# One barrier between the stages of a decoder kernel, instead of two

### What is the reference?

```python
x = x + L0_attn(layernorm(x))           # 16 heads of 64, ALiBi, causal, 2 null keys
x = x + L0_xattn(layernorm(x), ctx)     # 8 heads, 77 context rows
x = x + L0_ffn(layernorm(x))            # 160 experts, top 8, silu
x = x + L1_attn(layernorm(x))           # 16 heads of 8, causal
x = x + L1_xattn(ctx, ctx, layernorm(x), mask)
x = x + L1_ffn(layernorm(x))            # 8 experts, top 2, clipped swiglu
```

### What does the change do?

The second barrier is left out, except behind the last stage. So that the next stage may start while the semaphores of the last one are still being cleared, a stage takes its semaphores from a list of the numbers that were free before the clear: two stages in a row share none. The clear is now GpSimd's first work behind the block's barrier, ahead of its program of the next stage. All five blocks in the source (one of them is used by two stages) are opened with `no_gpsimd_drain=True`.

```diff
     def __init__(self, nc, ctx, dram, out):
...
-        self.sems = []
+        self.sems, self.fresh = [], list(nc.free_semaphores)
...
     def sem(self, name):
-        self.sems.append(self.nc.alloc_semaphore(name=name))
+        self.sems.append(self.nc.alloc_semaphore(name=name, num=self.fresh.pop(0)))
         return self.sems[-1]
 
-    def end_stage(self):
-
+    def end_stage(self, last):
+
+        self.fresh = list(self.nc.free_semaphores)
         self.nc.clear_and_free_semaphores(self.sems)
-        self.nc.all_engine_barrier()
+        if last:
+            self.nc.all_engine_barrier()
         self.sems = []
...
-        with nc.Block() as block:
+        with nc.Block(no_gpsimd_drain=True) as block:
...
         for stage in STAGES:
             stage(k)
-            k.end_stage()
+            k.end_stage(stage is STAGES[-1])
```

### Where does the old version spend its time?

The page is one execution under the profiler, slowest core; times in us unless marked ns, Lnnn a source line. Parts: engine busy times, 40 slices in busy tenths (PEclk is TensorE's granted clock), DMA queues, the critical chain, the costliest instruction groups (busy, mean ns, idle before and its releaser), DMA issues. The chain is left out here.

```text
span 418.9 us, 6828 instructions; the slowest of 8 cores (413.3 to 418.9 us)
## 1 busy us (share of the span) xinstructions
PE 369.5 (88%) x2149; PEld 250.1 (60%) x2149; DVE 276.0 (66%) x716; ACT 268.4 (64%) x599; POOL 238.9 (57%) x302
## 2 busy tenths in 40 slices
PE   8978799999889878999999999998767877787995
PEld 3756556565764636767777777754345555454695
DVE  4886777886326558599776666782777773644765
ACT  3896768876103727998888988761257874572552
POOL 4402988765108732589988888794413442781343
PEclk9996999999987969999999999999688899998599
DMA  7720000000000031522233221100710000000000
GB/s 156 144 52 2 1 2 2 1 2 0 2 0 2 2 96 52 155 77 75 77 100 103 66 86 52 50 27 0 226 75 1 3 0 2 2 2 0 1 2 13
DMA packets 28516, 17.87 MB, mean 43 GB/s; under 512 B 3576, under 2 KB 27584, under 8 KB 28480
## 3 DMA queue, kind: packets, MB, share of 16 engines
q1 hardware_dynamic: 28480, 17.44, 15.6%
HBM read 17.30 MB, written 0.13 MB: 42 GB/s over the span
## 5 line engine op out<-in xcount | busy, mean ns | idle before, releaser
L1595 ACT ACTIVATE f_act_h<-ps 128x512 f32<-128x512 f32 x80 | 47.1, 598 | 12.8 <-PE ps L254 11.7
L1611 DVE TENSOR_TENSOR f_hid<-f_act_h,ps 128x512 f32<-128x512 f32 x80 | 50.7, 677 | 4.0 <-PE ps L1490 4.0
L1458 POOL TENSOR_TENSOR f_hl<-f_hid,f_hh 128x512 fp32r<-128x512 f32 x39 | 50.8, 1307 | 2.6 <-ACT f_hh L1567 2.6
L1615 DVE TENSOR_TENSOR f_hl<-f_hid,f_hh 128x512 fp32r<-128x512 f32 x34 | 32.9, 968 | 26.7 <-ACT f_hh L1567 26.2
L1567 ACT ACTIVATE f_hh<-f_hid 128x512 fp32r<-128x512 f32 x73 | 45.8, 630 | 6.0 <-DVE f_hid L1611 6.0
L490 POOL TENSOR_SCALAR a_prob<-a_prob,a_rsum 128x130 f32<-128x130 f32 (+3 forms) x64 | 35.8, 576 | 19.5 <-DVE a_rsum L729 19.3
L604 ACT ACTIVATE a_prob<-a_sc,a_nmax 128x130 f32<-128x130 f32 (+3 forms) x64 | 35.4, 555 | 8.1 <-DVE a_nmax L722 7.6
L1450 POOL TENSOR_TENSOR f_gl<-f_raw_g,f_gh 128x512 fp32r<-128x512 f32 x20 | 30.1, 1503 | 17.3 <-ACT f_gh L1551 17.3
L260 PE MATMUL ps<-nothing 128*128 128x512 bf16 x95 | 33.2, 518 | 6.2 <-PEq L107 4.4
L1747 POOL TENSOR_SCALAR a_prob<-a_prob,a_rsum 128x256 f32<-128x256 f32 (+1 forms) x32 | 18.3, 586 | 32.0 <-DVE a_rsum L1794 32.0
L722 DVE CUSTOM_DVE_ANT_0 a_sc<-ps,a_bias 128x130 f32<-128x130 f32 (+3 forms) x64 | 28.3, 490 | 10.8 <-PE ps L845 7.1
(11 more groups left out here) (333 smaller groups left out, 910.1 us busy)
## 6 DMA issues: line engine op xcount, KB each, us to landing
f_raw_g<-in_expert_gates SPq DMA_DIRECT2D x20, 256.0 KB, 3.4
f_raw_d<-in_expert_downs SPq DMA_DIRECT2D x20, 256.0 KB, 3.0
f_dense<-in_dense_pairs SPq DMA_DIRECT2D x4, 768.0 KB, 9.7
a_qn<-in_L_attn_w_q SPq DMA_DIRECT2D x1, 512.0 KB, 6.0
a_kn<-in_L_attn_w_kv SPq DMA_DIRECT2D x1, 512.0 KB, 8.2
a_vv<-in_L_attn_w_kv SPq DMA_DIRECT2D x1, 512.0 KB, 9.2
a_wo<-in_L_attn_w_out SPq DMA_DIRECT2D x1, 512.0 KB, 6.2
x_resid<-in_x SPq DMA_DIRECT2D x1, 256.0 KB, 3.3
```

The costliest lines, as they stand in the source:

```text
L1458: pool.tensor_tensor(hl[w % R][:], hid[w % R][:], hh[w % R][:].bitcast(F32), ALU.subtract).then_inc(s["hl_odd"], 1)
L1595: act.activation(act_h[w % RA][:], k.bank(HB[w % len(HB)]), ACT.Silu).then_inc(s["act_done"], 1)
L1611: v.tensor_tensor(hid[w % R][:], act_h[w % RA][:], k.bank(CB[w % len(CB)]), ALU.mult).then_inc(s["hid_done"], 1)
L1615: v.tensor_tensor(hl[w % R][:], hid[w % R][:], hh[w % R][:].bitcast(F32), ALU.subtract).then_inc(s["hl_even"], 1)
```

### How long did it take before?

| | before |
|---|---|
| median time of 3 runs, us | 419.57 |
| time of the profiled execution, us | 420.56 |
| its span, slowest core (2), us | 418.9 |
| spans of the 8 cores, us | 413.3 to 418.9 |
| granted TensorE clock of core 2 / of the others | 0.936 / 0.950 to 0.960 |
| busy: TensorE, VectorE, ScalarE, GpSimd | 88%, 66%, 64%, 57% |
| idle of VectorE ahead of the first statistics of stages 2 to 6, us | 5.0 |

### What was predicted before the run?

VectorE was taken to hold the chain at boundaries, TensorE and layernorm-led dependence chains the stages behind. 3.6 - 0.3 = 3.3 us, less 0.2 absorbed, gives 3.1 us: 416.5 us, range 415.3 to 418.4.

### Faster or slower?

New time over old: 0.9933, so faster.

| | before | after |
|---|---|---|
| median time, us (8 runs each) | 419.64 | 417.09 |
| lowest to highest, us | 417.94 to 420.28 | 416.33 to 418.42 |
| profiled execution: time / span of its slowest core, us | 420.56 / 418.9 | 416.33 / 414.6 |
| spans of the 8 cores, us | 413.3 to 418.9 | 411.2 to 414.6 |
| granted TensorE clock of the cores | 0.936 to 0.960 | 0.944 to 0.959 |

The ratio of after to before is 0.9933, 95% interval 0.9906 to 0.9960: of 419.64 us that is 2.8 us less (1.7 to 3.9). The changed kernel is faster, by a little less than the forecast 3.1 us.

A forecast was written before the change was run, and what follows sets the result against it.

The forecast's parts named there:

- The second barrier is worth 0.73 us a boundary, 3.6 us in all: Between stages: VectorE's releases from first and second barrier lie 0.7, 0.9, 0.6 us apart; mean 0.73, 3.6 us over five.
- Leaving GpSimd's drain off is worth nothing: Inside the blocks: removing GpSimd's drain gains nothing, because GpSimd ends before VectorE at each boundary.
- The clear costs 0.3 us in the expert stage and hides elsewhere: Head of next stage: GpSimd's clear and short drain, about 0.3 us, delay the expert stage's fill and power; elsewhere hidden.
- 0.2 us is absorbed by other waits: At the boundaries: where another wait ends last, say 0.2 us of the 3.3 us sum is lost, leaving 3.1 us.
- Stages behind a boundary begin with the layernorm's chain, so the shift carries on: Later stages: bound by TensorE and dependence chains starting with the layernorm, so the shift should carry to the end.
- A lower granted clock could turn it round; one per cent less would eat the gain and more, 421 us: Slowest core: stages meet the clock at other moments, one per cent less gives 421 us; chance of slower 0.05.

### Why was the prediction right, and where it was off?

The main cause: at each of the five boundaries all engines met twice, and the second meeting, with GpSimd's clear inside it, stood between VectorE's last addition and its first statistics of the next layernorm. That stretch fell from 5.01 to 1.91 us over the five, on every core of two profiled executions each. With a second barrier put back ahead of the clear it was 3.58 us: so 1.67 us of the 3.10 were the bare meeting. The other 1.43 us were the wait for GpSimd's clear, net of what leaving off GpSimd's drain did to the same stretch; between two kernels that both lack that drain, one with the clear inside the second meeting and one with it behind, it was 5.08 - 3.58 = 1.50 us. The kernel became 2.8 us faster (ratio 0.9933, 0.9906 to 0.9960); forecast were 3.1 us and 416.5 us, measured 417.09. The sum came out so near in part by luck, since two of its terms were off in opposite directions. The new semaphore numbers, the third part of the change, were not tried alone; they stand in the kernel of 3.58 us as well.

- *The second barrier is worth 0.73 us a boundary, 3.6 us in all.* Nearly right: with one barrier and the drain left in, the stretch fell by 3.46 us. Three boundaries (0.7, 0.9 and 0.6 us between VectorE's releases from the two barriers) had been taken for all five, and the two dearest were among them; at the other two the releases lie 0.64 and 0.59 us apart. Five times 0.73 is 3.7 besides, not 3.6.
- *Leaving GpSimd's drain off is worth nothing.* This is the step that failed. It has a cost in the trace: with the drain put back, each stretch was about 0.31 us and not 0.38, 0.36 us less over five. Without GpSimd's drain the arrival of VectorE, ScalarE and TensorE at the barrier is an event of its own behind the engine's own drain, and VectorE, which arrives last, shows two events where it had one. That GpSimd arrives early, which the forecast went by, was true and beside the point, since the option changed how other engines arrive. The timed runs don't show this cost: put at one clock (a fit over all executions of a core's span against its granted clock) the kernel with the drain put back was 0.4 us slower than the changed one and not 0.36 faster, and the kernel before was as fast without the drain as with it.
- *The clear costs 0.3 us in the expert stage and hides elsewhere.* Right: the first normalized rows came 3.28 us behind the statistics in that stage instead of 2.93, and at unchanged distance in the other four. With GpSimd's fill of 128x2048 elements moved from ahead of the layernorm's power to behind it, they came at 2.63.
- *0.2 us is absorbed by other waits.* Not seen: the boundaries and the fill give 3.10 - 0.35 = 2.75 us, and the spans, put at one clock, fell by 2.7 and 2.9 us. With an error of 0.3 us on each, 0.2 us could hide in that. By the trace, the cost of the drain's option (0.36 us) stood in place of this term, and that the two are near in size is luck.
- *Stages behind a boundary begin with the layernorm's chain, so the shift carries on.* Borne out by that same agreement; none of the stages 2 to 4 became longer behind its first rows in the means of either pair of profiled executions, stage 5 stayed at 19.1 us, and stage 6 changed by +0.4 us in one pair and -0.3 in the other.
- *A lower granted clock could turn it round; one per cent less would eat the gain and more, 421 us.* It didn't, and the price was too high: a core's span changes by 2.7 us for 0.01 of granted clock, which would have left 416.5 + 2.7 = 419.2 us. But the size of these swings was real: stage 1, which ends ahead of the first boundary, took 117.4 and 119.3 us in the two first profiles and 117.2 and 116.9 in the next two. One pair of executions out of the first eight of each could have shown anything from a loss (417.94 us before, 418.42 after) to a gain of 4 us (420.28 and 416.33).

### What carries over to other kernels?

Price a barrier at the engine that arrives last: here from the end of VectorE's last instruction to the start of its next. A bare meeting of five engines was 0.33 us, and bookkeeping of one engine between two meetings was paid by all (1.50 us over five boundaries, 0.30 each); move such work behind the meeting, to an engine that is not needed at once, and look at what that engine does first. An option that takes an instruction away can change the form of the whole barrier, so count the events of every engine before and after, not only the one named in the option. Where the clock moves spans by as much as the change does, add up the stretches that the change touches on all cores, and check the sum against spans put at one clock.

### What did the runs show of the hardware?

- In the three kernels with two barriers a boundary, GpSimd loses some 0.3 us at the one between stages 2 and 3, and not always at the same place. With two barriers and the clear behind them, on core 0, the clear ended at 149.7 us (149.5 + 0.196) and the fill began at 150.05, with nothing shown between. In the changed kernel there is no such gap, with or without the drain: the fill began 0.07 us behind the clear's end. In the kernel before, the gap lay inside the second barrier, between GpSimd's drain at 148.0 and its event at 148.4 on core 0, where all engines waited for it: that boundary cost 1.20 us, the others 0.89 to 1.08. Without the drain in the blocks it lay behind that barrier, ahead of the fill, and this boundary fell to 1.00 us while the others grew. So a part of what the change gained at this boundary was this gap. Its cause was not tried.

```profile
L109 POOLq EVENT_SEMAPHORE_RANGE_CLEAR  x1: 196/196/196, 149.5 to 149.5; - x1
```

```profile
150.05 1.80 POOL L1464 MEMSET f_parts<- 128x2048 bf16 x1 [2.64 <-remote]
```

- The granted clock behind one and the same boundary differed between cores of one execution. In the kernel before, into the first expert stage, it was 0.50 from the statistics to the rows on all eight cores; with one barrier and the drain put back it stayed at 1.00 on three of eight. The Trainium skill (page "TensorE: Matmul & The Clock Gate", section "What's actually happening") says that the moment of the change differs from run to run for the same kernel. The traces agree: on core 0 of the kernel before, the clock came back to full 5.8 us behind the first expert stage's statistics in one execution and 3.6 us in the other.
